# Channel totals of an NNMF convolution block: the last addition moves from TensorE to VectorE, and strip B's sum moves behind the first steps of the next run

## Chip, cores and metric

The kernel runs on all 8 cores of one Trainium2 chip. Each core works on one of the 8 images and the cores exchange nothing. The metric is the device time in microseconds (us) of the slowest core; lower is better. Engines are called by the names of the profile: PE (TensorE, the matrix engine), DVE (VectorE), ACT (ScalarE), POOL (GpSimd), SP (SyncE, which here issues DMAs).

## The reference, cut to what matters

```python
def body(i, h):
    recon = conv_transpose2d(h, w, padding, groups)
    ratio = x / (recon + EPS)
    h = h * conv2d(ratio, w, padding, groups)
    h = h / (h.sum(axis=1, keepdims=True) + EPS)
    return h
lax.fori_loop(0, 25, body, h0)
```

Image 96 x 56 x 56, 4 groups of 24 channels, 3 x 3 taps. A layer norm stands ahead of the loop, and a layer norm and a two-layer perceptron behind it. The convolutions of the loop's 25 iterations run from 46.7 to 855.7 us of the 916.8 us span.

## The kernel before

**Layout.** The 56 image rows lie in 14 slots of 4 rows: each of the 128 partitions is one of 4 rows of a slot (32 partitions, of which 24 are channels of a group), and the free dimension is the slot and the column. The 14 slots are cut into two strips, A and B, of 7 slots, so one group of one strip is a tile of 128 x 392 numbers, a "plane", called here A0 to A3 and B0 to B3. For the transposed convolution strip B takes 8 slots (128 x 448).

**One iteration.** For each plane TensorE makes the transposed convolution in f16: `h` is split into a high part and a low part, and six "high" steps (`transposed_high`, line 423) and three "low" steps (`transposed_low`, line 430) go into one PSUM bank. Every step is a pair of matmuls (line 419) on both halves of the array. ScalarE makes a seed of 1/recon by logarithm and exponential (lines 644 and 650), VectorE refines it (`newton`, line 883), GpSimd multiplies it with x (`xseed_step`, line 355), and VectorE forms the ratio (`ratio`, line 889). ScalarE copies the ratio of strip B one row on (`copy_ratio`, lines 659 and 660), DMAs do so for strip A. TensorE then makes the convolution in f32 (`conv`, line 458, three pairs of matmuls; the profile shows each f32 matmul as two records), and VectorE multiplies the result into `h` (`product`, line 897).

**The channel totals,** where the change is. For every strip the four products have to be summed over all 96 channels. GpSimd adds planes 0, 1 and 2 into the tile `usum` (`partial_sum`, lines 363 and 366); TensorE multiplies `usum` with a matrix of -1 and, in the same PSUM group, plane 3 of `h` (`channel_sum`, lines 466 and 470). ScalarE makes a seed of the inverse (`sum_seed`, lines 589 and 592), VectorE refines it in two instructions (`channel_inverse`, lines 904 and 907) and scales the four planes (`normalise`, line 910).

**The planes go back.** ScalarE rounds each plane to f16 into `h_even` (`high_part`, line 670); GpSimd makes the low part (`low_part`, line 371); the copies one row down and up into `h_odd` are made by VectorE for the high part (`shift_down` line 916, `shift_up` line 920; for planes A0 and A3 by ScalarE, lines 676 and 680) and by DMAs of SP for the low part (`shift_low`, lines 300 and 301).

**Order.** It is written out by hand, one list for each engine; an engine takes its list in order, and semaphores tie the lists together. TensorE runs: strip B's sum of the iteration before, the transposed steps of A (high A0, high A1, low A0, high A2, low A1, high A3, low A2, low A3), those of B0 to B3, then `conv` B0, A0 to A3, strip A's sum, `conv` B1 to B3. VectorE runs, at the turn of an iteration: `product` A1 to A3, the first half of strip A's inverse, `product` B1, its second half, and then planes of A normalised between the products and copies.

Of the kernel before, what the change touches and what calls it, by code (L numbers as in the profile page):

```python
# [12 lines left out]
GROUPS = 4  # L13
# [23 lines left out]
A, B = range(STRIPS)  # L37
# [8 lines left out]
def nth(it, g):  # L46

    return it * GROUPS + g + 1


def build_nnmf_block(nc, x_shifted, x_phases, w_taps, ln_params, w1, b1, w2, b2, out):
    f32, f16 = mybir.dt.float32, mybir.dt.float16
    ALU = mybir.AluOpType
# [15 lines left out]
    with ExitStack() as ctx:  # L69
# [3 lines left out]
        def sem(name):  # L73
            return ctx.enter_context(nc.semaphore(name))

        def strip_sems(name):
            return [sem(f"{name}_a"), sem(f"{name}_b")]
# [15 lines left out]
        usum = sb("usum", [128, SLOTS, W])  # L93
# [8 lines left out]
        negones = sb("negones", [128, 128])  # L102
# [36 lines left out]
        def channel_bank(s):  # L139
            return bank(GROUPS * s + GROUPS - 2, h_size(s))  # L140
# [19 lines left out]
        def h_slots(s):  # L160
            return slice(H_CUT[s], H_CUT[s + 1])
# [10 lines left out]
        def h_plane(s, g):  # L172
            return h[:, g, h_slots(s), :]
# [58 lines left out]
        lo_shifted = plane_sems("lo_shifted")  # L232
        part_done = [sem("part_done_a"), sem("part_done_b")]
        chan_done = [sem("chan_done_a"), sem("chan_done_b")]
        log_done = sem("log_done")
        norm_seed_ready = sem("norm_seed_ready")
        norm_step = sem("norm_step")
# [158 lines left out]
        def _(pe):  # L396
# [28 lines left out]
            def transposed_high(it, s, g):  # L425
                if it > 0 and s == A and g in BY_ACT:
                    pe.wait_ge(hi_by_act, (it - 1) * len(BY_ACT) + BY_ACT.index(g) + 1)
                elif it > 0:
                    pe.wait_ge(hi_by_dve[s], shifted_by_dve(it - 1, s, g))
                transposed_steps(it, s, g, range(0, HIGH_STEPS))  # L430
# [16 lines left out]
                                         start=n == 0, stop=n == HIGH_STEPS - 1, skip_group_check=True)  # L447
                last.then_inc(recon_done[s], 1)

            def conv(it, s, g):  # L450
                pe.wait_ge(r_by_act, nth(it, g))
                if s == A:
                    pe.wait_ge(r_by_dma[g], (it + 1) * SHIFT_DMA)
                a, e = H_CUT[s], H_CUT[s + 1]
                dst = conv_bank(s, g)
                for kx in range(3):
                    for tile, src in ((0, r_even), (64, r_odd)):
                        last = pe.matmul(dst[tile:tile + 64], wt_c[:, g, kx, :, :].rearrange("p a b -> p (a b)"),  # L458
                                         src[:, g, a:e, kx:kx + W],
                                         start=kx == 0, stop=kx == 2, skip_group_check=True)  # L460
                last.then_inc(conv_done[s], 1)

            def channel_sum(it, s):
                pe.wait_ge(part_done[s], (it + 1) * 2)
                for tile in (0, 64):
                    pe.matmul(channel_bank(s)[tile:tile + 64], negones[:, tile:tile + 64], usum[:, h_slots(s), :],  # L466
                              start=True, stop=False, skip_group_check=True)
                pe.wait_ge(u_ready[s], nth(it, GROUPS - 1))
                for tile in (0, 64):
                    last = pe.matmul(channel_bank(s)[tile:tile + 64], negones[:, tile:tile + 64],  # L470
                                     h_plane(s, GROUPS - 1), start=False, stop=True, skip_group_check=True)
                last.then_inc(chan_done[s], 1)
# [41 lines left out]

            for it in range(N_ITER):
                if it > 0:
                    channel_sum(it - 1, B)
                    transposed_high(it, A, 0)
                    transposed_high(it, A, 1)
                    transposed_low(it, A, 0)  # L520
                    transposed_high(it, A, 2)
                    transposed_low(it, A, 1)
                    transposed_high(it, A, 3)
                    transposed_low(it, A, 2)
                    transposed_low(it, A, 3)
                    for g in range(GROUPS):
                        transposed_high(it, B, g)
                        transposed_low(it, B, g)
                conv(it, B, 0)
                for g in range(GROUPS):  # L530
                    conv(it, A, g)
                channel_sum(it, A)
                conv(it, B, 1)
                conv(it, B, 2)
                if it == LAST:
                    y_mean(A)
                conv(it, B, 3)
# [212 lines left out]
        def _(dve):  # L750
# [141 lines left out]
            def product(it, s, g):  # L892
                dve.wait_ge(conv_done[s], nth(it, g))
                if it == 0:
                    dve.tensor_scalar(h_plane(s, g), conv_bank(s, g), h_fill, None, ALU.mult).then_inc(u_ready[s], 1)
                else:
                    dve.tensor_tensor(h_plane(s, g), h_plane(s, g), conv_bank(s, g), ALU.mult)\  # L897
                        .then_inc(u_ready[s], 1)

            def channel_inverse(it, s, between=None):  # L900

                total, seed_of_it = channel_bank(s), norm_strip(norm, s, h_size(s))
                dve.wait_ge(norm_seed_ready, norm_seed_rank(it, s) + 1)
                step(dve.scalar_tensor_tensor(total, total, -EPS * H_SCALE, seed_of_it, ALU.add, ALU.mult))  # L904
                if between:
                    between()
                step(dve.scalar_tensor_tensor(total, total, 2.0, seed_of_it, ALU.add, ALU.mult))  # L907

            def normalise(it, s, g):
# [3 lines left out]
            def shift_down(it, s, g):  # L913
                a, e = H_CUT[s], H_CUT[s + 1]
                dve.wait_ge(hi_ready[s], nth(it, g))
                dve.tensor_copy(h_odd[64:128, g, 0, a:e, 2:2 + W], h_even[0:64, g, 0, a:e, 2:2 + W])

            def shift_up(it, s, g):
                a, e = H_CUT[s], H_CUT[s + 1]
                dve.tensor_copy(h_odd[0:64, g, 0, a + 1:e + 1, 2:2 + W], h_even[64:128, g, 0, a:e, 2:2 + W])\  # L920
                    .then_inc(hi_by_dve[s], 1)

            def shift_high(it, s, g):
                shift_down(it, s, g)
                shift_up(it, s, g)
# [6 lines left out]
            for it in range(N_ITER):  # L932
                newton(it, A, 0)
                if it > 0:
                    newton(it, A, 1)
                    shift_high(it - 1, B, 3)
                ratio(it, A, 0)
                newton(it, B, 0)
                ratio(it, B, 0)
                if it == 0:  # L940
                    conv_weights()
                    newton(it, A, 1)
                ratio(it, A, 1)
                newton(it, B, 1)
                if it == 0:
                    ratio(it, B, 1)
                    normalise_x(A, 2)
                    normalise_x(B, 2)
                    newton(it, A, 2)
                else:  # L950
                    newton(it, A, 2)
                    ratio(it, B, 1)
                ratio(it, A, 2)
                if it == 0:
                    normalise_x(A, 3)
                    normalise_x(B, 3)
                newton(it, A, 3)
                ratio(it, A, 3)
                newton(it, B, 2)
                ratio(it, B, 2)  # L960
                product(it, B, 0)
                product(it, A, 0)
                newton(it, B, 3)
                ratio(it, B, 3)
                for g in range(1, GROUPS):
                    product(it, A, g)
                if it == LAST:
                    channel_inverse(it, A)
                else:
                    channel_inverse(it, A, between=lambda: product(it, B, 1))  # L970
                    normalise(it, A, 0)
                    product(it, B, 2)
                    normalise(it, A, 1)
                    normalise(it, A, 2)
                    product(it, B, 3)
                    shift_down(it, A, 1)
                    normalise(it, A, 3)
                    shift_up(it, A, 1)
                    shift_down(it, A, 2)
                    channel_inverse(it, B)  # L980
                    shift_up(it, A, 2)
                    normalise(it, B, 0)
                    normalise(it, B, 1)
                    normalise(it, B, 2)
                    shift_high(it, B, 0)
                    normalise(it, B, 3)
                    shift_high(it, B, 1)
                    shift_high(it, B, 2)
# [69 lines left out]
```

## Time and profile before

| what | value |
|---|---|
| median of 3 runs | 918.88 us (918.48 to 921.03) |
| the profiled execution | 918.56 us, its span 916.8 us on core 5 |
| PE busy | 879.0 us (96%) |
| DVE busy | 670.4 us (73%) |
| ACT busy | 563.0 us (61%) |
| POOL busy | 486.6 us (53%) |
| granted clock of TensorE, mean of core 5 | 0.988 |

The span is the time from the first to the last instruction of the slowest core; 1.8 us of the profiled time lie outside it. Busy means that an instruction was running on the engine. Matmuls overlap in the pipeline, so a busy PE can still be waiting at places. The times in the rows below are microseconds from the span's start.

### The profile page before, as it was taken

What the parts mean: (1) busy time and instruction counts of PE and PEld (TensorE: products, weight loads), DVE (VectorE), ACT (ScalarE), POOL (GpSimd) and SP (SyncE); (2) the same over time, 40 slices, a digit from 0 to 9 for tenths busy, and PEclk for the clock granted to TensorE, in tenths of its full rate; (3) what the DMA queues carried; (4) which work ended last, traced back from release to release, by engine and by line L of the source; (5) the groups of instructions that cost most, each with busy time, mean ns of one, the idle gap of its engine ahead of it and who ended that gap; (6) DMA issues with size and microseconds to landing.
All of it is one profiled execution on the core that took longest, in us unless ns stands there. A gap on an engine that the chain in (4) does not pass through costs nothing.

```text
span 916.8 us, 17280 instructions; the slowest of 8 cores (911.7 to 916.8 us)
## 1 busy us (share of the span) xinstructions
PE 879.0 (96%) x6636; PEld 420.2 (46%) x6636; DVE 670.4 (73%) x1303; ACT 563.0 (61%) x1064; POOL 486.6 (53%) x512
## 2 busy tenths in 40 slices
PE   7779999999999999999999999999999999999688
PEld 4434445444544544544454454445445445444234
DVE  6868768767877876877787787778778768777731
ACT  3738567556756856765675675567568557656252
POOL 2237556556655755655675565566557556556000
PEclk9989999999999999999999999999999999999898
DMA  4032113112212211211221121122122112112142
GB/s 114 11 95 72 33 42 73 43 35 67 56 38 54 71 35 41 72 48 41 59 60 40 47 72 39 43 64 56 37 54 72 35 39 73 48 38 61 70 151 77
DMA packets 58627, 52.14 MB, mean 57 GB/s; under 512 B 16208, under 2 KB 58288, under 8 KB 58416
## 3 DMA queue, kind: packets, MB, share of 16 engines
q1 hardware_dynamic: 52320, 48.32, 20.7%
q10 hardware_dynamic: 6224, 2.71, 1.2%
q8 instruction: 52, 0.85, 0.4%
q14 instruction: 31, 0.25, 0.1%
HBM read 6.63 MB, written 4.42 MB: 12 GB/s over the span
## 4 chain that ended last, share of the span: by engine, by line
PE 80%; ACT 5%; DMA 5%; DVE 5%; POOL 2%; issue 2%; SPq 1%; POOLq 0%; DVEq 0%
PE ps L458 41%; PE ps L419 26%; PE ps L470 4%; PE ps L466 3%; PE ps L405 3%; DMA h_odd<-h_even 3%; ACT norm L589 2%; ACT norm L592 1%; DVE ps L907 1%; DVE ps L904 1%; PE ps L572 1%; DMA xn<-in_x_shifted_dram 1%; POOL h_even L371 1%; PE ps L557 1%; DMA n_scratch<-xn 1%
## 5 line engine op out<-in xcount | busy, mean ns | idle before, releaser
L458 PE MATMUL ps<-r_even,wt_c 128*64 128x392 f32 x1200 | 406.4, 494 | 5.6 <-ACT r_odd L660 3.7
L458 PE MATMUL ps<-r_odd,wt_c 128*64 128x392 f32 x1200 | 406.4, 494 | 0.0
L419 PE MATMUL ps<-h_odd,wt_t 128*64 128x392 f16 (+1 forms) x1728 | 326.0, 345 | 6.0 <-DMA h_odd<-h_even 3.6
L419 PE MATMUL ps<-h_even,wt_t 128*64 128x392 f16 (+1 forms) x1728 | 326.0, 345 | 0.0
L355 POOL TENSOR_TENSOR xseed<-xn,seed 128x392 f32<-128x392 f32 (+1 forms) x200 | 214.7, 1090 | 102.9 <-ACT seed L650 92.2
L458 PEld LDWEIGHTS ps<-r_even,wt_c 128*64 128x64 f32 x1200 | 162.1, 136 | 217.3 <-issue 192.1
L419 PEld LDWEIGHTS ps<-h_odd,wt_t 128*64 128x64 f16 x1728 | 183.9, 109 | 143.4 <-DVE h_odd L920 16.4
L371 POOL TENSOR_TENSOR h_even<-h,h_even 128x392 f16<-128x392 f32 x192 | 167.5, 888 | 70.4 <-ACT h_even L670 69.8
L419 PEld LDWEIGHTS ps<-h_even,wt_t 128*64 128x64 f16 x1728 | 183.9, 109 | 0.2
L458 PEld LDWEIGHTS ps<-r_odd,wt_c 128*64 128x64 f32 x1200 | 161.9, 136 | 12.6 <-issue 12.5
L897 DVE TENSOR_TENSOR h<-h,ps 128x392 f32<-128x392 f32 x192 | 105.3, 559 | 84.9 <-PE ps L458 84.8
L889 DVE SCALAR_TENSOR_TENSOR r_even<-ps,xseed 128x392 f32<-128x392 f32 x200 | 117.0, 595 | 35.1 <-POOL xseed L355 31.7
L363 POOL TENSOR_TENSOR usum<-h 128x392 f32<-128x392 f32 x50 | 50.8, 1016 | 155.3 <-DVE h L897 147.6
L670 ACT ACTIVATE h_even<-h 128x392 f16<-128x392 f32 x192 | 96.0, 525 | 47.1 <-DVE h L910 46.3
L589 ACT ACTIVATE norm<-ps,guard 128x392 f32<-128x392 f32 (+1 forms) x56 | 33.0, 590 | 140.2 <-PE ps L470 129.6
L644 ACT ACTIVATE seed<-ps,guard 128x392 f32<-128x392 f32 (+1 forms) x200 | 117.8, 600 | 1.6
L883 DVE SCALAR_TENSOR_TENSOR ps<-ps,seed 128x392 f32<-128x392 f32 x200 | 114.6, 595 | 0.8
L650 ACT ACTIVATE seed<-seed 128x392 f32<-128x392 f32 (+1 forms) x200 | 107.9, 551 | 4.8
L910 DVE SCALAR_TENSOR_TENSOR h<-h,ps 128x392 f32<-128x392 f32 x200 | 105.3, 558 | 2.7
L659 ACT ACTIVATE r_odd<-r_even 64x392 f32<-64x392 f32 x100 | 53.1, 531 | 40.7 <-DVE r_even L889 39.4
L366 POOL TENSOR_TENSOR usum<-usum,h 128x392 f32<-128x392 f32 x50 | 50.8, 1017 | 40.0 <-DVE h L897 36.6
L904 DVE SCALAR_TENSOR_TENSOR ps<-ps,norm 128x392 f32<-128x392 f32 x50 | 28.7, 574 | 55.6 <-ACT norm L592 54.1
(77 smaller groups left out, 644.5 us busy)
## 6 DMA issues: line engine op xcount, KB each, us to landing
h_odd<-h_even SPq DMA_DIRECT2D x384, 52.5 KB, 2.0
r_odd<-r_even SPq DMA_DIRECT2D x100, 101.5 KB, 2.1
r_odd<-r_even SPq DMA_DIRECT2D x100, 87.0 KB, 2.2
x_res<-in_x_phases_dram SPq DMA_DIRECT2D x1, 1568.0 KB, 6.8
y_scratch<-h SPq DMA_DIRECT2D x2, 784.0 KB, 7.6
n_scratch<-xn SPq DMA_DIRECT2D x2, 784.0 KB, 5.1
m_n<-n_scratch SPq DMA_DIRECT2D x8, 147.0 KB
m_y<-y_scratch SPq DMA_DIRECT2D x8, 147.0 KB
```

The source lines that it names most:

```text
L355: pool.tensor_tensor(seed_plane(xseed, g, s), xn_plane(s, g), seed_plane(seed, g, s), ALU.mult)\
L371: pool.tensor_tensor(low, h_plane(s, g), high, ALU.subtract).then_inc(lo_ready[s], 1)
L419: last = pe.matmul(dst[tile:tile + 64], wt_t[:, w_part, g, kx, :, :] .rearrange("p a b -> p (a b)"), src[:, g, h_part, a:e, col:col + W], ...
L458: last = pe.matmul(dst[tile:tile + 64], wt_c[:, g, kx, :, :].rearrange("p a b -> p (a b)"), src[:, g, a:e, kx:kx + W], start=kx == 0, stop ...
L644: act.activation(seed_plane(seed, g, s), recon_bank(s, g), ACT.Ln, bias=guard[:, eps:eps + 1], scale=-1.0).then_inc(recon_logged[s], 1)
L650: act.activation(dst, dst, ACT.Exp, scale=-1.0).then_inc(seed_ready[s], 1)
L659: act.activation(r_odd[0:64, g, h_slots(B), 1:1 + W], r_even[64:128, g, h_slots(B), 1:1 + W], ACT.Copy)
L670: act.activation(h_even[:, g, 0, h_slots(s), 2:2 + W], h_plane(s, g), ACT.Copy)\
L883: dve.scalar_tensor_tensor(prod, prod, -eps, seed_plane(seed, g, s), ALU.add, ALU.mult)\
L889: dve.scalar_tensor_tensor(r_even[:, g, r_slots(s), 1:1 + W], recon_bank(s, g), 2.0, seed_plane(xseed, g, s), ALU.add, ALU.mult).then_inc( ...
L897: dve.tensor_tensor(h_plane(s, g), h_plane(s, g), conv_bank(s, g), ALU.mult)\
L910: dve.scalar_tensor_tensor(h_plane(s, g), h_plane(s, g), H_SCALE, channel_bank(s), ALU.mult, ALU.mult).then_inc(h_ready[s], 1)
```

## The change

Before, TensorE sums `usum` (planes 0 to 2) and plane 3 in one PSUM group: two pairs of f32 matmuls for each strip. Now VectorE first adds plane 3 into `usum` (the new function `total`, line 914 of the changed kernel, one addition of two 128 x 392 f32 tiles that both lie in SBUF), and TensorE runs one pair of matmuls on the finished `usum` (`channel_total`, line 470). Strip A's sum no longer stands between `conv` A3 and `conv` B1 but ahead of the last tap of `conv` B1. Strip B's sum no longer stands ahead of the next iteration's transposed steps but behind the six high steps of A0. VectorE's list changes with it: `product` B1 stands ahead of both halves of strip A's inverse, and the copies of planes A1 and A2 are no longer taken apart by other work. The sums of the last iteration's strip B, and the work on ScalarE, GpSimd and SP, are as before.

```diff
-            def conv(it, s, g):
+            def conv(it, s, g, between=None):
...
                 for kx in range(3):
+                    if kx == 2 and between:
+                        between()
...
+            def channel_total(it, s):
+
+                pe.wait_ge(total_done[s], it + 1)
+                for tile in (0, 64):
+                    last = pe.matmul(channel_bank(s)[tile:tile + 64], negones[:, tile:tile + 64], usum[:, h_slots(s), :],
+                                     start=True, stop=True, skip_group_check=True)
+                last.then_inc(chan_done[s], 1)
...
                 if it > 0:
-                    channel_sum(it - 1, B)
                     transposed_high(it, A, 0)
+                    channel_total(it - 1, B)
                     transposed_high(it, A, 1)
...
-                channel_sum(it, A)
-                conv(it, B, 1)
+                conv(it, B, 1, between=lambda: channel_total(it, A))
...
-            def channel_inverse(it, s, between=None):
+            def total(it, s):
+                strip = usum[:, h_slots(s), :]
+                dve.wait_ge(part_done[s], (it + 1) * 2)
+                dve.wait_ge(u_ready[s], nth(it, GROUPS - 1))
+                dve.tensor_tensor(strip, strip, h_plane(s, GROUPS - 1), ALU.add).then_inc(total_done[s], 1)
+
+            def channel_inverse(it, s):
...
-                if between:
-                    between()
...
+                total(it, A)
                 if it == LAST:
                     channel_inverse(it, A)
                 else:
-                    channel_inverse(it, A, between=lambda: product(it, B, 1))
+                    product(it, B, 1)
+                    channel_inverse(it, A)
                     normalise(it, A, 0)
                     product(it, B, 2)
                     normalise(it, A, 1)
                     normalise(it, A, 2)
                     product(it, B, 3)
-                    shift_down(it, A, 1)
+                    total(it, B)
+                    shift_high(it, A, 1)
                     normalise(it, A, 3)
-                    shift_up(it, A, 1)
-                    shift_down(it, A, 2)
+                    shift_high(it, A, 2)
                     channel_inverse(it, B)
-                    shift_up(it, A, 2)
                     normalise(it, B, 0)
```

VectorE, from `product` B3 to the first `normalise` of strip B, before (916 and 920 are the copies, 910 `normalise`, 904 and 907 the inverse):

```order
L897 TENSOR_TENSOR h<-h,ps 128x392 [waits conv_done_b]
L916 COPY h_odd<-h_even 64x7x56 [waits hi_ready_a]
L910 SCALAR_TENSOR_TENSOR h<-h,ps 128x392
L920 COPY h_odd<-h_even 64x7x56
L916 COPY h_odd<-h_even 64x7x56 [waits hi_ready_a]
L904 SCALAR_TENSOR_TENSOR ps<-ps,norm 128x392 [waits norm_seed_ready]
L907 SCALAR_TENSOR_TENSOR ps<-ps,norm 128x392 [waits norm_step]
L920 COPY h_odd<-h_even 64x7x56 [waits norm_step]
L910 SCALAR_TENSOR_TENSOR h<-h,ps 128x392 x3
```

The same place in the changed kernel, whose line numbers are other ones (907 `product`, 914 `total`, 930 and 934 the copies, 924 `normalise`, 920 and 921 the inverse):

```order
L907 TENSOR_TENSOR h<-h,ps 128x392 [waits conv_done_b]
L914 TENSOR_TENSOR usum<-usum,h 128x392 [waits u_ready_b,part_done_b]
L930 COPY h_odd<-h_even 64x7x56 [waits hi_ready_a]
L934 COPY h_odd<-h_even 64x7x56
L924 SCALAR_TENSOR_TENSOR h<-h,ps 128x392
L930 COPY h_odd<-h_even 64x7x56 [waits hi_ready_a]
L934 COPY h_odd<-h_even 64x7x56
L920 SCALAR_TENSOR_TENSOR ps<-ps,norm 128x392 [waits norm_seed_ready]
L921 SCALAR_TENSOR_TENSOR ps<-ps,norm 128x392 [waits norm_step]
L924 SCALAR_TENSOR_TENSOR h<-h,ps 128x392 [waits norm_step]
```

The addition stands in front of all that follows `product` B3; `normalise` A3 no longer parts the two copies of A1, and all four copies stand ahead of strip B's inverse.

TensorE at the end of `conv` B3, before (458 `conv`, 466 and 470 the sum, 419 a high step of A0):

```order
L458 MATMUL ps<-r_odd,wt_c 64x392
L466 MATMUL ps<-usum,negones 64x392 [waits part_done_b]
L466 MATMUL ps<-usum,negones 64x392
L470 MATMUL ps<-h,negones 64x392 [waits u_ready_b]
L470 MATMUL ps<-h,negones 64x392
L419 MATMUL ps<-h_odd,wt_t 64x392 [waits hi_by_act]
L419 MATMUL ps<-h_even,wt_t 64x392
```

In the changed kernel strip B's sum follows the last of the twelve matmuls of high A0 (420 is a transposed step, 470 the sum), and high A1 follows it:

```order
L420 MATMUL ps<-h_odd,wt_t 64x392
L420 MATMUL ps<-h_even,wt_t 64x392
L470 MATMUL ps<-usum,negones 64x392 [waits total_done_b]
L470 MATMUL ps<-usum,negones 64x392
L420 MATMUL ps<-h_odd,wt_t 64x392 [waits hi_by_dve_a]
L420 MATMUL ps<-h_even,wt_t 64x392
```

The sum has one pair of matmuls in place of two, waits for VectorE alone, and has moved past the high steps of A0.

## Rows read from the trace of the kernel before

**Rows 1.** The page, part 1: busy time, share of the span, instructions.

```profile
PE 879.0 (96%) x6636; PEld 420.2 (46%) x6636; DVE 670.4 (73%) x1303; ACT 563.0 (61%) x1064; POOL 486.6 (53%) x512
```

**Rows 2.** The chain of waits around 400 to 445 us: start, duration, engine, line.

```profile
399.95 0.54 ACT norm L592
...
432.36 0.54 ACT norm L592
...
434.14 0.28 DVE h_odd L920
...
434.47 10.54 PE ps L419 x109
```

**Rows 3.** Timeline of PE: start, duration, line, out<-in, count, [idle before <-releaser].

```profile
422.51 0.83 PE L466 MATMUL ps<-usum,negones 128*64 128x392 f32 x4
423.34 0.88 PE L470 MATMUL ps<-h,negones 128*64 128x392 f32 x4
424.05 0.49 PE L458 MATMUL ps<-r_even,wt_c 128*64 128x392 f32 x1
...
431.52 0.34 PE L419 MATMUL ps<-h_odd,wt_t 128*64 128x392 f16 x1
...
432.61 0.36 PE L419 MATMUL ps<-h_odd,wt_t 128*64 128x392 f16 x1
```

**Rows 4.** Timeline of DVE, same turn of an iteration.

```profile
422.72 0.56 DVE L897 TENSOR_TENSOR h<-h,ps 128x392 f32<-128x392 f32 x1 [1.41 <-PE ps L458]
425.45 0.57 DVE L904 SCALAR_TENSOR_TENSOR ps<-ps,norm 128x392 f32<-128x392 f32 x1 [2.16 <-ACT norm L592]
...
426.79 0.57 DVE L907 SCALAR_TENSOR_TENSOR ps<-ps,norm 128x392 f32<-128x392 f32 x1
...
428.22 0.56 DVE L897 TENSOR_TENSOR h<-h,ps 128x392 f32<-128x392 f32 x1 [0.26 <-PE ps L458]
...
430.19 0.56 DVE L897 TENSOR_TENSOR h<-h,ps 128x392 f32<-128x392 f32 x1 [0.47 <-PE ps L458]
430.79 0.89 DVE L916 COPY h_odd<-h_even 64x392 f16<-64x392 f16 x1
...
432.29 0.27 DVE L920 COPY h_odd<-h_even 64x392 f16<-64x392 f16 x1
...
434.44 1.51 DVE L910 SCALAR_TENSOR_TENSOR h<-h,ps 128x392 f32<-128x392 f32 x3
```

**Rows 5.** Timeline of POOL, same turn.

```profile
428.86 1.01 POOL L366 TENSOR_TENSOR usum<-usum,h 128x392 f32<-128x392 f32 x1 [0.89 <-DVE h L897]
429.83 2.55 POOL L371 TENSOR_TENSOR h_even<-h,h_even 128x392 f16<-128x392 f32 x3
```

**Rows 6.** Timeline of POOL and DVE ahead of the loop, line 854 against line 355.

```profile
39.61 1.03 POOL L355 TENSOR_TENSOR xseed<-xn,seed 128x392 f32<-128x392 f32 x1 [34.43 <-ACT seed L650]
...
39.85 1.27 DVE L854 SCALAR_TENSOR_TENSOR xn<-xn,norm 128x448 f32<-128x448 f32 x1
...
48.99 1.09 DVE L854 SCALAR_TENSOR_TENSOR xn<-xn,norm 128x392 f32<-128x392 f32 x2
...
49.63 1.34 POOL L355 TENSOR_TENSOR xseed<-xn,seed 128x392 f32<-128x392 f32 x1 [4.44 <-DVE xn L854]
```

**Rows 7.** DMA issue of low B0 by SP; first low step of B0; page, part 6.

```profile
437.06 0.58 SPq L301 DMA_DIRECT2D h_odd<-h_even  x1
...
439.22 0.36 PE L419 MATMUL ps<-h_odd,wt_t 128*64 128x448 f16 x1
...
h_odd<-h_even SPq DMA_DIRECT2D x384, 52.5 KB, 2.0
```

**Rows 8.** Timelines of DVE, ACT and PEld where the last ratio reaches conv A3.

```profile
451.05 0.62 DVE L889 SCALAR_TENSOR_TENSOR r_even<-ps,xseed 128x448 f32<-128x448 f32 x1
...
452.25 0.58 ACT L660 ACTIVATE r_odd<-r_even 64x448 f32<-64x448 f32 x1
...
452.88 0.13 PEld L458 LDWEIGHTS ps<-r_even,wt_c 128*64 128x64 f32 x1 [0.45 <-ACT r_odd L660]
```

More of the change, by code:

```diff
@@ L234, in build_nnmf_block @@
         chan_done = [sem("chan_done_a"), sem("chan_done_b")]
+        total_done = strip_sems("total_done")
         log_done = sem("log_done")
```

## The prediction

> **What bounds the kernel now.** I read the page's busy times first. PE is busy 96% of the span and DVE 73% [rows 1], which invites the short answer: take a quarter of the sums' matmul pairs off PE and the kernel is that much shorter. The second view, the chain of waits, says otherwise. At every turn of an iteration the chain leaves PE: it runs through ACT's seed of strip B's total, DVE's inverse and a copy into `h_odd`, and only then back to PE [rows 2]. The same step of that chain (ACT, line 592) starts at 399.95 and 432.36, so one iteration takes 32.41 us. Third, the end of the iteration: the last ratio leaves DVE at 451.67, ACT has copied it at 452.83, and only then does PE load the weights of `conv` A3, after 0.45 us of idle time put down to that copy [rows 8]. So PE waits for DVE's list at least once in each iteration, though busy 96%. A copy one row on that DVE makes is 0.27 us long when it runs alone and 0.89 us while POOL makes low parts [rows 4, 5]. Hence the question is not how much PE is spared, but when DVE comes to strip B's first `normalise`, which now starts at 434.44 [rows 4]; all that follows on DVE keeps its order.
>
> **Strip A, PE.** I keep the turn's clock and hold `conv` A3 where it is. PE's sum of strip A began at 422.51, its second half waited for `product` A3 until 423.34, and `conv` B1 began at 424.05 [rows 3]. Now `conv` B1 begins at 422.51. Its first two taps take 4 times 0.33 us (a strip's `conv` of six records takes 1.98 us), to 423.83. DVE ends `product` A3 at 423.28 as before; `total` A starts 0.03 later and is taken at 0.56 us, as the other 128 x 392 f32 instructions of two inputs [rows 4]; nothing of POOL stands beside it, since POOL's next addition waits for `product` B1. It ends at 423.87, PE hears of it 0.06 us later (423.28 to 423.34 before), and waits 0.10 us. The one pair left takes 0.71 us (423.34 to 424.05), the last tap 0.66, and `conv` B2 begins at 425.30 in place of 426.03: **PE is 0.73 us ahead**, the 0.83 us of the removed first half less the 0.10.
>
> **Strip A, DVE.** The total itself comes 0.59 us later (423.93 for 423.34), so the inverse starts at 426.04 in place of 425.45. The halves of an inverse lie 0.60 us apart. With `product` B1 no longer between them, `normalise` A0 starts at 427.24, and `product` B2 0.48 us behind it (three instructions in 1.51 us) at 427.73, 0.49 earlier than before. POOL's second addition and its low parts start 0.49 us earlier too [rows 5]: low A0 runs from 429.34 to 430.19, 0.85 us each.
>
> **Strip B, the term that decides.** `product` B3 follows PE: 429.46 to 430.02. Behind it now stands `total` B, from 430.05. It has two inputs in SBUF, and POOL is in low A0. The nearest rows are of line 854, which also reads two SBUF tiles. Started in the middle of a POOL addition that ended at 40.64, it ended at 41.12, 0.48 us later for 448 columns [rows 6], so 0.42 for 392. By that, `total` B ends no earlier than 430.19 + 0.42 = 430.61, which is also its undisturbed end. The other way round, a POOL instruction of 1.03 us that came up while line 854 ran took 1.34 us and ended 0.89 us behind it [rows 6]: it is held, and ends its own length less 0.14 us after DVE's end. So low A1 ends at 430.61 + 0.71 = 431.32, and low A2 at 432.17. The copies of A1 come next. The one in the trace that met a low part ended 0.15 us behind it (431.68 against 429.83 + 1.70 = 431.53) [rows 4, 5]. So the copy down ends at 431.47, and the copy up, which before stood behind `normalise` A3 and ran clear in 0.27 us, starts at 431.50 inside low A2 and ends at 432.32. Then `normalise` A3 to 432.91, the two copies of A2, clear of POOL (low A3 needs `normalise` A3), to 433.51, the inverse of B from 433.54, and `normalise` B0 at 434.74, **0.30 us later than before** (434.44). The total of B is no longer what it waits for: its sum can start at 430.67, and by strip A's lag from the sum to the inverse (423.34 to 425.45, 2.11 us) the seed is there at 432.78. Late next is DVE's own list.
>
> **Does the 0.30 pass through?** On PE: the DMA of low B0 was issued at 437.06 and lands some 2.0 us on, and PE came to low B0 at 439.22 [rows 7], so 0.16 us of slack cover half of it there; what PE has gained ahead of this point ends in waits, the longest of about 1.0 us ahead of high A1 (from 430.67 + 0.71 to 432.38). On DVE: the list from `normalise` B0 to the last ratio is as before, and PE's `conv` A3 already waits for that ratio [rows 8]. I let all of it pass. 24 iterations have such a turn: 24 x 0.30 = 7.2 us. The last iteration only has strip A's total 0.59 us later, with its whole tail behind it: 0.6. Nothing is taken for the two PE pairs spared in an iteration: the idle time ahead of high A1 and low B0 takes them up. Sum +7.8 us on 918.56, the profiled execution's own time (0.32 under the median of 918.88): **926.4 us**.
>
> **Bounds of the unknown hold.** If `total` B and POOL's low parts don't hold each other at all, low A1 and A2 end at 431.04 and 431.89, the copies of A1 at 431.19 and 432.04, and `normalise` B0 starts at 434.46: +0.02, so 24 x 0.02 + 0.6 = 1.1, 919.7 us. If POOL's low A1 takes its turn ahead of the waiting `total` B, that ends at 431.04 + 0.42 = 431.46, low A2 at 432.17, the copies of A1 at 432.32 and 432.62, and `normalise` B0 starts at 435.04: +0.60, 933.6 us. I take the value between, since in the trace a DVE instruction that waited came ahead of POOL's next one (the copy ended 0.15 us behind the second of three low parts, not behind the third).
>
> **Rivals.** *The spared matmuls count (faster).* If the copies of A1 ran clear of POOL, 0.30 us each with the gap, DVE would be through with them and with A2's at 432.40, and would wait for the seed of B until 432.78; `normalise` B0 would start at 433.98, 0.46 earlier: 24 x -0.46 + 0.6 = -10.4, 908.2 us. For it speaks PE's 96%; against it the 0.89 us copy, with POOL in three low parts in a row at just that time. It decides from the point where the copy up of A1 ends before 432.02. Chance 0.13. *No hold:* 919.7 us, no change that can be told; line 854 speaks against it; 0.14. *The waiting POOL instruction is held whole:* POOL ends its full 0.85 us behind `total` B, low A1 at 431.46 and low A2 at 432.31, the copies of A1 at 431.61 and 432.46, `normalise` B0 at 434.88, +0.44: 24 x 0.44 + 0.6 = 11.2, 929.8 us; 0.12. The Trainium skill ("SBUF — State Buffer", who interferes with whom) states it so: a VectorE instruction with two SBUF inputs contends with a GpSimd instruction that reads SBUF, and whichever comes second blocks fully. The row of line 355 shows 0.14 us less than a full block, and I go by the row. *POOL goes first:* 933.6 us, 0.11.
>
> **How the numbers follow.** The forecast has the remaining 0.50, with a range of its own from 922 to 930. The range of 918 to 935 takes in both bounds and leaves out the faster rival, 0.13, and little else. About 0.3%, 2.8 us, is what a measurement of this kernel can tell from no change. Faster by more: 0.13. Within it: 0.14, the case without a hold. Slower by more: 0.50 + 0.12 + 0.11 = 0.73.
>
> **What would show it.** Right, if in the changed kernel's trace (1) the step from one turn to the next is about 32.7 us; (2) the copies of A1 (lines 930 and 934) both take 0.8 us or more behind `total` B, and `total` B itself stays near 0.56; (3) PE waits about 1 us for line 934 ahead of high A1, and its busy share falls; (4) DVE's inverse of B (line 920) starts right behind a copy and no longer waits for ACT. Steps (2) and (4) are wrong if the inverse still waits for ACT's seed: then the faster rival holds. If `total` B takes 1.3 us, POOL goes first. If the period stays at 32.4 with (2) and (4) in place, the 0.30 did not pass through.

## The result and the profile after

The changed kernel takes **933.52 us** (median) against 918.85 us of the kernel before in the same session: ratio 1.0149, 95% interval 1.0126 to 1.0172, so 11.6 to 15.8 us slower. The forecast was 926.4 us with a range of 918 to 935: the sign and the range hold, the size is too small by about half. Medians here and below are of all executions of a kernel, ratios and intervals of those in the fast state alone. The profiled execution took 932.76 us, its span 931.0 us on core 5.

The page of the changed kernel, part 1, answers to [rows 1]:

```profile
PE 857.9 (92%) x6440; PEld 404.6 (43%) x6440; DVE 709.3 (76%) x1352; ACT 565.1 (61%) x1064; POOL 495.8 (53%) x512
```

PE has 21 us less work and the kernel is 14 us longer; what was spared has become waiting. Timeline of VectorE in one turn, the same as in [rows 4] but 5.07 us later (`product` A3 at 427.79 in place of 422.72). Line numbers are those of the changed kernel:

```profile
427.79 0.56 DVE L907 TENSOR_TENSOR h<-h,ps 128x392 f32<-128x392 f32 x1 [1.41 <-PE ps L461]
428.46 0.57 DVE L914 TENSOR_TENSOR usum<-usum,h 128x392 f32<-128x392 f32 x1
...
431.19 0.57 DVE L920 SCALAR_TENSOR_TENSOR ps<-ps,norm 128x392 f32<-128x392 f32 x1
...
434.62 0.56 DVE L907 TENSOR_TENSOR h<-h,ps 128x392 f32<-128x392 f32 x1 [0.23 <-PE ps L461]
435.29 0.57 DVE L914 TENSOR_TENSOR usum<-usum,h 128x392 f32<-128x392 f32 x1
435.88 0.84 DVE L930 COPY h_odd<-h_even 64x392 f16<-64x392 f16 x1
436.73 0.83 DVE L934 COPY h_odd<-h_even 64x392 f16<-64x392 f16 x1
...
438.77 0.57 DVE L920 SCALAR_TENSOR_TENSOR ps<-ps,norm 128x392 f32<-128x392 f32 x1
...
439.99 0.56 DVE L924 SCALAR_TENSOR_TENSOR h<-h,ps 128x392 f32<-128x392 f32 x1
```

Timeline of POOL beside it (372, the low parts), to be held against [rows 5]:

```profile
434.49 2.94 POOL L372 TENSOR_TENSOR h_even<-h,h_even 128x392 f16<-128x392 f32 x3
```

`total` B takes its plain 0.57 us; it is POOL that is held: three low parts took 2.55 us before and take 2.94. Both copies of A1 now run inside them, 0.84 and 0.83 us. Timeline of PE (470 the sum, 420 the first step of high A1) and of ACT (the exponential that ends the seed of B):

```profile
435.91 0.88 PE L470 MATMUL ps<-usum,negones 128*64 128x392 f32 x4
...
437.62 0.36 PE L420 MATMUL ps<-h_odd,wt_t 128*64 128x392 f16 x1 [0.83 <-DVE h_odd L934]
```

```profile
437.45 0.53 ACT L602 ACTIVATE norm<-norm 128x392 f32<-128x392 f32 x1
```

PE waits 0.83 us for the copy up of A1. The seed is there at 437.98 and VectorE starts the inverse at 438.77, 0.79 us later: the inverse no longer waits for it. The waits of the whole run for copies and low DMAs (engine, line, releaser; total, times, longest), before:

```profile
PEld ps L419 <- DVE h_odd L920: 16.4, 42, 0.5
...
PEld ps L419 <- DMA h_odd<-h_even: 9.3, 18, 1.4
```

and in the changed kernel:

```profile
PEld ps L420 <- DVE h_odd L934: 44.8, 41, 1.5
...
PEld ps L420 <- DMA h_odd<-h_even: 29.4, 48, 1.9
...
PE ps L420 <- DVE h_odd L934: 22.0, 34, 0.8
```

A turn is counted here from one `product` A3 to the next. Over all cores and turns the shortest rose from 32.40 to 32.84 us and the median from 32.42 to 32.89; the 24 turns together took 782.6 us before and 794.0 now (mean of the cores): 11.4 us. From the last `product` A3 to the end it is 2.4 us longer, the stretch up to the first 0.7 shorter: 13.1 us in all.

### The profile page after: what moved, and what is told of

It is laid out like the page before. It is cut to its first block, busy times and chain, and to the rows that moved or that the text cites. A ratio compares the mean times of both kernels' runs of the same rounds, so it can differ in the third digit from the quotient of the medians.

```text
span 931.0 us, 16962 instructions; the slowest of 8 cores (924.4 to 931.0 us)
## 1 busy us (share of the span) xinstructions
PE 857.9 (92%) x6440; PEld 404.6 (43%) x6440; DVE 709.3 (76%) x1352; ACT 565.1 (61%) x1064; POOL 495.8 (53%) x512
## 4 chain that ended last, share of the span: by engine, by line
PE 63%; DVE 15%; DMA 9%; ACT 5%; POOL 4%; issue 2%; SPq 1%; DVEq 0%; POOLq 0%
PE ps L461 41%; PE ps L420 15%; DMA h_odd<-h_even 6%; DVE h L924 3%; DVE h_odd L934 3%; DVE h_odd L930 3%; PE ps L406 3%; POOL h_even L372 3%; PE ps L470 2%; DVE usum L914 1%; DVE h L907 1%; ACT h_even L680 1%; POOL xseed L356 1%; PE ps L582 1%; DVE ps L921 1%
## 5 line engine op out<-in xcount | busy, mean ns | idle before, releaser
L420 PE MATMUL ps<-h_odd,wt_t 128*64 128x392 f16 (+1 forms) x1728 | 333.1, 346 | 36.7 <-DVE h_odd L934 22.0
L420 PE MATMUL ps<-h_even,wt_t 128*64 128x392 f16 (+1 forms) x1728 | 333.0, 346 | 0.0
L420 PEld LDWEIGHTS ps<-h_odd,wt_t 128*64 128x64 f16 x1728 | 179.4, 109 | 197.8 <-DVE h_odd L934 44.8
L372 POOL TENSOR_TENSOR h_even<-h,h_even 128x392 f16<-128x392 f32 x192 | 176.7, 936 | 82.4 <-ACT h_even L680 81.9
L420 PEld LDWEIGHTS ps<-h_even,wt_t 128*64 128x64 f16 x1728 | 179.3, 109 | 0.6
L934 DVE COPY h_odd<-h_even 64x392 f16<-64x392 f16 x144 | 80.4, 558 | 2.0
```

What stands on the lines that cost most here:

```text
L372: pool.tensor_tensor(low, h_plane(s, g), high, ALU.subtract).then_inc(lo_ready[s], 1)
L420: last = pe.matmul(dst[tile:tile + 64], wt_t[:, w_part, g, kx, :, :] .rearrange("p a b -> p (a b)"), src[:, g, h_part, a:e, col:col + W], ...
```

## Experiments

Theory of the list (VectorE's): the time is set by when VectorE comes to strip B's first `normalise`, and what delays it is two copies of A1 back to back inside POOL's low parts. Rival: the added 0.57 us of work on VectorE counts as such. Each kernel ran beside the kernel before on the same chip (918.2 to 919.6 us there). Below, "period" is the turn that most turns of a kernel share or come down to.

### Which part of the change costs

**e1**, the changed kernel with the copies parted as before:

```diff
-                    shift_high(it, A, 1)
+                    shift_down(it, A, 1)
                     normalise(it, A, 3)
-                    shift_high(it, A, 2)
+                    shift_up(it, A, 1)
+                    shift_down(it, A, 2)
                     channel_inverse(it, B)
+                    shift_up(it, A, 2)
```

> The changed kernel with its two additions, but the copies of A1 and A2 parted by other work as they were before (copy down A1, normalise A3, copy up A1, copy down A2, B's inverse, copy up A2). List theory (the copies of A1, issued back to back, each end only with one of POOL's low parts, and B's inverse stands behind them): the copy up of A1 still ends at 432.49 on the turn's clock, but normalise A3 is done beside low A2, so that B's inverse waits for its seed, at about 432.95 (2.17 us behind the end of total B at 430.78, as strip A shows), and normalise B0 starts at about 434.46, +0.02 against before: a period near 32.4 and 918 to 923 us. Added-work rival (the two additions of 0.67 us a turn with their gaps are the cost): as the changed kernel, 930 to 935 us.

Measured 926.34 us, ratio 1.0060 [1.0036, 1.0083]. The period is 32.43, +0.02 as the list gives it, so of the 0.46 us that the change adds to a turn the copies' order is nearly all. But the median turn is 32.63, and the ratio stands for 5.5 us over the kernel before where the list gives 1.1 (24 x 0.02 + 0.6): half a miss.

**e2**, the kernel before with that order alone, nothing added and nothing taken off PE (the reverse edit on the old list).

> The kernel before, without any addition on VectorE and with TensorE's order as before; only the copies of A1 and A2 on VectorE stand back to back ahead of B's inverse, as in the change. List theory: copy down A1 430.79 to 431.68, copy up from 431.71 inside low A2 (to 432.38), so to 432.51; normalise A3 to 433.10, the copies of A2 to 433.70, inverse at 433.73, normalise B0 at 434.94 in place of 434.44: +0.50, 24 times: +12 us, about 931 us, the whole loss of the change without its additions. Added-work rival: nothing is added and one copy is taken out from behind the inverse (0.30 us), so 911 to 919 us.

Measured 927.64 us, 1.0088 [1.0060, 1.0117], period 32.90: +0.49 us in a turn without one added instruction. The loss needs no addition. The whole time rose by 8 us and not by the 12 expected: the mean turn lies 0.07 us over the period here and 0.20 in the kernel before.

**e4**, the changed kernel with a second addition of the same size behind `total` B, whose result nobody reads (one of its inputs lies in PSUM, so it tests the added time and not a second hold of POOL):

```diff
                     total(it, B)
+                    dve.tensor_tensor(work[:, R_CUT[B]:R_CUT[B] + h_size(B), :], h_plane(B, 3), conv_bank(B, 3), ALU.add)
```

> The changed kernel with one more VectorE addition right behind total B (plane B3 plus its PSUM bank, into a tile that nothing reads), 0.56 us more on VectorE in each turn. List theory: the extra instruction ends at about 431.3, still ahead of the end of POOL's low A1 (431.52), for which the copy down of A1 waits in any case; so nothing moves: within 0.3% of the changed kernel, 931 to 937 us. Added-work rival: 24 x 0.5 = +12 us, about 946 us.

Measured 934.86 us, 1.0166 [1.0130, 1.0201], shortest turn 32.85 as in the changed kernel. Groups of VectorE's instructions, times executed, busy us, mean ns, idle us just ahead of them:

```profile
L914 DVE TENSOR_TENSOR usum<-usum,h 128x392 f32<-128x392 f32 x49 | 27.8, 567 | 5.1
L993 DVE TENSOR_TENSOR work<-h,ps 128x392 f32<-128x392 f32 x24 | 13.3, 556 | 0.0
```

13.3 us more on VectorE's list move the time by less than the intervals: the list waits for POOL's low A1 anyway. The rival (946) is out.

**e8**, strip B's half alone, strip A's sum left on PE.

> Strip B's half alone: total B on VectorE, one pair of PE behind high A0, copies back to back as in the changed kernel; strip A's sum on PE as before. PE is then not 0.65 us ahead at product B3, so product B3 ends where it did, at 430.75 on the turn's clock, and total B comes up while POOL's low A1 runs. List theory with the held addition: total B takes 1.1 us in place of 0.57, both copies of A1 are stretched behind it, normalise B0 starts 1.1 us later than before, period 33.5 us, 24 x 1.1 = 27, 946 us (940 to 950). Rival, halves add up (strip A's half costs nothing, so strip B's has the whole 14 us): 931 to 935. Rival, only the 0.6 us of the added instruction counts, less nothing: 24 x 0.6, 933. Rival, the spared pair counts and nothing else: under 919.

Measured 946.98 us, 1.0307 [1.0288, 1.0326], shortest turn 33.49. VectorE's timeline:

```profile
440.06 0.56 DVE L908 TENSOR_TENSOR h<-h,ps 128x392 f32<-128x392 f32 x1 [0.47 <-PE ps L461]
440.73 1.12 DVE L915 TENSOR_TENSOR usum<-usum,h 128x392 f32<-128x392 f32 x1
441.88 0.83 DVE L933 COPY h_odd<-h_even 64x392 f16<-64x392 f16 x1
```

Without strip A's 0.65 us of lead `total` B comes up inside low A1 and is itself held, 1.12 us for 0.57. One copy behind it is stretched, not both as expected (the copy up ran in 0.27 us), yet the period came out at the 33.5 expected. Half the change is twice as bad as the whole: strip A's half is what keeps strip B's clear of POOL.

**e3**, strip A's half alone, strip B's sum left on PE at its old place and the copies parted.

> Only strip A's half of the change: VectorE completes strip A's total, TensorE sums it ahead of the last tap of conv B1, product B1 stands ahead of A's inverse; strip B's sum, its two pairs and the order of the copies as before. List theory: PE is 0.65 us ahead at conv B3 as in the changed kernel; product B3 ends at 430.11, the sum of B is free to follow it at 430.17 (before 430.81), the copies of A1 are each alone or behind low A1, the seed of B is there at 432.28, normalise B0 starts at about 433.8, 0.63 earlier than before: 24 x -0.63 + 0.6, about 904 us. Added-work rival: one addition in place of two, so half of the loss, about 926 us. A bound by PE alone: the removed pair and its wait, 0.65 a turn, also about 903: against the list theory it tells nothing, but PE's idle time in the trace does.

Measured 918.50 us, 0.9999 [0.9980, 1.0018]: a clear miss. VectorE did as expected (`normalise` B0 at 433.81 of the turn's clock for 434.44, -0.63), and single turns came down to 31.83 us, yet the median was 32.49. Chain and waits of e3:

```profile
429.20 3.57 DMA h_odd<-h_even
432.77 0.04 issue
432.82 7.68 PE ps L420 x78
```

```profile
PEld ps L420 <- DMA h_odd<-h_even: 31.5, 55, 1.5
```

PE waits for the DMAs of the low parts, above all ahead of low A3: its weight loads stand idle there for 0.79 us in the median turn of all cores, 0.05 in the kernel before. The list set the time only as long as those DMAs were in time.

### Where the gain of e3 went

First theory: SP issues eight low DMAs of strip A back to back, 0.6 us each, and the last is late. **e5** takes one off it:

```diff
+                if (s, g) != (A, 3):
                     sp.dma_start(h_odd[0:64, g, 1, a + 1:e + 1, :], h_even[64:128, g, 1, a:e, :])\
                         .then_inc(lo_shifted[s][g], 16)
...
                     shift_up(it - 1, 3)
+                    shift_low_up(it - 1, 3)
```

(`shift_low_up` waits for low A3 and issues the same DMA from ACT.)

> Strip A's half alone, as in e3, and the second DMA of low A3 is issued by ACT behind its last copy of A3, in place of SP. In e3 VectorE's normalise B0 came 0.63 us earlier than in the kernel before, yet the time stood still: SP issued the eight low DMAs of strip A back to back, 0.6 us each, only 0.30 us earlier at the last, and PE waited 0.69 us ahead of low A3 in the median turn. Queue theory: SP's issuing was that limit. The last DMA of A3 is then issued some 0.7 us earlier, the wait ahead of low A3 goes, and the turn follows VectorE's list: period 31.8 us, 24 x -0.63 + 0.6 = -14.5, 905 us (902 to 910). Rival, PE's own work or the landing of the DMAs, not their issue, is the limit: 916 to 920, with the wait ahead of low A3 still there. Rival, the issue holds ACT's copy of B0 back by 0.5 us: normalise B0 as in e3, but low B0 later, 914 to 922.

Measured 915.45 us, 0.9972 [0.9953, 0.9992]. That is 3 us of the 14 hoped for. The second DMA of A3 was issued 0.65 us earlier than in e3 as meant (434.04 on the turn's clock for 434.69), but PE's idle time ahead of low A3 was still 0.50 us: SP's queue doesn't explain it. The records of the landings gave another theory. A pair of low DMAs is told complete by 32 signals, 16 for each DMA. In the kernel before, 1,228 of 1,536 pairs were complete 2.5 to 3.0 us after the first issue, nearly all within 2.67; 308 were after 3.0 to 4.3. In 187 of these, one or two of the 32 signals came late and the others in time; in 94, SP's second issue was itself held, 1.58 us behind the first in the median (0.50 to 0.65 in nine pairs of ten); the other 27 are of neither kind. The page's list of DMA queues (packets, MB, share) names another user of the 16 DMA engines; of the changed kernel:

```profile
q8 instruction: 51, 0.84, 0.4%
q14 instruction: 32, 0.26, 0.1%
```

These are loads of instructions, 16 KB each on q8, some 1.1 us long, and 8 KB each on q14. In the kernel before all 308 late pairs had a load of either queue beside them (running between 0.3 and 2.5 us behind the first issue; 295 of them one of q8), as had 160 pairs that were not late; of the 1,068 pairs without one, none was late. A load on q8 comes each time PE has gone through 256 records (mean 256.3; matmuls, weight loads and the four waits in a turn that stand by themselves in PE's list). The Trainium skill ("Advanced Engine Details and Errata", ISA Cache) gives 16 KB, 256 instructions, as the piece in which an engine's code is held; the trace agrees, with 16 KB a load and 256.3 records between two. A turn has 516 PE records before, 500 in the changed kernel and 508 in e3 and e5, so that two loads fall in each turn and drift, 4 records earlier, 12 later and 4 later in each turn. Before, they lay beside B3 in three turns of four, where PE has time (a late pair lands near 443.7 of the turn's clock, PE comes to low B3 at 444.46); in e3 they went over A1 and A2 to A3, where it has none.

**e6** (e1) and **e7** (the changed kernel), each with the DMA moved to ACT as in e5:

> Both totals on VectorE and the copies parted as before (e1), and the second DMA of low A3 issued by ACT as in e5. In e1 the shortest period was 32.43 us, 0.02 more than before, as VectorE's list gives it, but the mean turn was longer, with PE waiting for low DMAs in some turns. Queue theory: those waits come from SP's queue of low DMAs and go or shrink: mean period near 32.45, 24 x 0.02 + 0.6 + tail 1 = 2 over the kernel before, 921 us (918 to 923). Rival, the rest of e1 has another cause (the additions themselves beside POOL, PE's pair): 925 to 928, as e1.

> The changed kernel, with the second DMA of low A3 issued by ACT as in e5. List theory: the turn is set by VectorE's list from total B over the two copies of A1 that POOL's low parts stretch; the median period stays at 32.87 us and the time at 930 to 934, at most the 2 to 3 us less that irregular turns with a late low A3 cost. Rival, the changed kernel's loss is mostly the wait for low DMAs (their records stand ahead of 48 weight loads): it falls to 919 to 925.

Measured 923.41 us, 1.0049 [1.0032, 1.0066], and 932.09 us, 1.0130 [1.0105, 1.0155]. e7 is as the list has it; e6 lies just above the first of its two expectations, with a late pair of A3 still in 28 of 192 turns (61 in e1).

### The instruction loads by themselves

**e9** and **e10** are e5 with one narrow matmul more in a turn, whose result the next one overwrites (4 records, so 512 in a turn: the loads stand still), and narrow ones ahead of the loop, 11 in e9 and 44 in e10, whose number sets where they stand:

```diff
+            for _ in range(11):
+                pe.matmul(ps[0:64, 0:8], negones[:, 0:64], negones[:, 0:8], start=True, stop=True)
...
             def channel_sum(it, s):
                 pe.wait_ge(part_done[s], (it + 1) * 2)
+                for _ in range(1 if s == B else 0):
+                    pe.matmul(channel_bank(s)[0:64, 0:1, :], negones[:, 0:64], usum[:, h_slots(s).start:h_slots(s).start + 1, :],
+                              start=True, stop=True, skip_group_check=True)
```

> The kernel of e5 with one narrow matmul more in each turn, whose result the next matmul overwrites, and 11 narrow ones ahead of the loop. In the traces so far the DMA engines fetch 16 KB of instructions each time PE has gone through 256 records (matmuls and weight loads); a low DMA whose issue lies from 1.0 us behind to 1.5 us ahead of the start of such a load landed 2.3 to 4.2 us after it, any other 2.0 us. A turn of e5 has 508 PE records, so the loads come 4 records later in each turn and reached A1, A2 and then A3 in nearly all turns. With one f32 matmul more a turn has 512 records and the loads stand still; the 11 ahead put them at about 427.7 and 441 us of the turn's clock, between the DMAs that PE waits for. Load theory: low A3 lands in time in nearly all turns, the period is 31.8 us throughout, 24 x -0.62 + 0.6 = -14.3, 905 us (903 to 909). Rival, e5's loss lies in the landing of DMAs as such or in PE's own work: 914 to 917 as e5.

> The same kernel as e9 in the loop, instruction for instruction; ahead of the loop stand 44 narrow matmuls in place of 11, 132 PE records more. The instruction loads then come at about 435 us of the turn's clock in every turn, beside the second DMA of low A3, and again near 449. Load theory: low A3 lands 1.2 to 2 us late in nearly every turn and PE waits 0.7 to 1.3 us ahead of it: period 32.5 to 33.1, and the time 15 to 30 us over e9's, 920 to 935; of this up to 4 us may be the head, where the matmuls ahead of the loop stand in front of the first sums. Rival, the loads' place doesn't matter: e9's time, plus up to 4 us.

Measured **907.18 us**, 0.9862 [0.9845, 0.9879], and 926.68 us, 1.0086 [1.0070, 1.0102]: 19.5 us between two kernels with the same loop. Not all of it is the loads' place: the 33 more narrow matmuls make the stretch up to the first `product` A3 5.8 us longer (66.05 for 60.25, mean of the cores; up to 4 expected). The 24 turns take 766.0 and 781.2 us, and these 15.2 us are the loads. Nine turns of ten in e9 took 31.89 to 31.91 us; in e10 the median is 32.52. Pairs of A3 that took over 3.0 us: none and all of 192; PE's weight loads stand idle ahead of low A3 for 0.05 and 0.82 us in the median. In e9 the pairs of B3 are late in every turn, where PE has time. The waits of e9, then of e10:

```profile
PEld ps L421 <- DVE h_odd L947: 14.8, 24, 0.6
...
PEld ps L421 <- DMA h_odd<-h_even: 1.5, 7, 0.4
```

```profile
PEld ps L421 <- DMA h_odd<-h_even: 24.9, 27, 2.2
...
PE ps L421 <- DMA h_odd<-h_even: 14.7, 25, 1.8
```

The chain of e10 in one turn, and its DMA queues from 438.0 to 442.5 us:

```profile
438.73 3.96 DMA h_odd<-h_even
442.69 0.04 issue
442.73 3.41 PE ps L421 x33
```

```profile
q1 hardware_dynamic: 400, 0.27, 25.0%
q10 hardware_dynamic: 80, 0.05, 4.9%
q8 instruction: 1, 0.02, 2.1%
```

The first DMA of A3 is issued at 438.73, one load falls beside the pair, and PE starts low A3 4.00 us later. In e9 the chain of the same part of a turn holds no DMA at all:

```profile
431.96 3.88 PE ps L421 x40
435.84 11.20 PE ps L462 x68
```

**e11**, the changed kernel with 512 records (three narrow matmuls in PE's wait behind `total` B) and 11 ahead:

> The changed kernel with three narrow matmuls more in each turn, in PE's wait behind total B, and 11 ahead of the loop: 512 PE records in a turn in place of 500, so that the instruction loads stand still, clear of the low DMAs as in e9. List theory: the irregular turns go, every turn takes the 32.87 us that VectorE's list sets, 24 x 0.46 + 0.6 + about 1 of tail = 12.6 over the kernel before less what its own irregular turns cost (0.2 x 24 = 5): 926 to 930. Rival, the changed kernel's loss comes from where the loads fall: 919 or less. Rival, the loads play no part: 932 to 935.

Measured 928.11 us, 1.0099 [1.0083, 1.0115]; three turns of four took 32.85 to 32.87 us. The irregular turns (longer than the period, mostly with a late pair) are gone and the list's 0.46 us a turn stays: that is the change's own price against the undisturbed turn of the kernel before, 32.41.

**e12**, e9 without the DMA on ACT:

> Strip A's half alone, all low DMAs issued by SP as in e3, with e9's 512 PE records in a turn and its 11 narrow matmuls ahead of the loop, so that the instruction loads stand clear of the low DMAs of strip A. Load theory alone: SP's second issue of A3 lay at 434.69 on the turn's clock in e3, lands 2.0 us later at 436.69, and PE comes to low A3 at 437.03 in e9; B0's second DMA lands at 438.76 and PE comes to low B0 at 438.71: at most 0.2 us of waiting in a turn, 907 to 912, and the issue by ACT was not needed. Queue theory as e5 put it, SP's issuing is a limit of its own: PE waits 0.3 us or more ahead of low A3 also with the loads clear, period 32.2 or more, 914 to 919.

Measured **906.81 us**, 0.9873 [0.9853, 0.9893], median turn 31.90. Its waits for low DMAs:

```profile
PEld ps L420 <- DMA h_odd<-h_even: 0.9, 3, 0.3
```

SP's queue was no limit; the loads alone had taken e3's gain. Strip A's half with the loads clear beats both kernels, by 11 to 12 us the one before and by some 26 the changed one. Not all of the 11 to 12 is strip A's half: the kernel before itself loses 24 x 0.20 = 4.8 us to irregular turns, and it wasn't run with its loads clear.

## Why the prediction was right, and where its size was off

The steps of the turn, on its clock (start, or start to end; medians over 18 turns of core 5):

```
step                 before           predicted        measured
total A              -                423.31 - 423.87  423.39 - 423.95
inverse A            425.45           426.04           426.12
product B2           428.22           427.73           427.81
low A0 (POOL)        429.83           429.34           429.42
product B3           430.19           429.46           429.54
total B              -                430.05 - 430.61  430.21 - 430.78
low A1, end          431.55           431.32           431.52
copy up A1, end      432.56           432.32           432.49
inverse B            432.92           433.54           433.70
normalise B0         434.44           434.74           434.92
```

- **The deciding term held in kind.** The two copies of A1 stand back to back in POOL's low parts, PE's lead ends in a wait for line 934 (0.83 us for the 1.0 told), its busy share fell, and the inverse of B starts behind a copy. Signs (2) to (4) came nearly as written; e1 and e2 show that it is the copies' order, and e4 that it isn't the added time.
- **The hold was sized right.** Low A1 ended 0.74 us behind `total` B; 0.71 was taken from line 854 against line 355 [rows 6]. The Trainium skill ("SBUF — State Buffer", who interferes with whom) has whichever comes second block fully, which would be 0.88 here; the trace doesn't agree, by 0.14 us. That the rival of a whole hold, 929.8, lies nearer to the result is due to the next point.
- **The step that missed: what lies between `product` and `total`.** I let a total start 0.03 us behind its product, as VectorE's instructions follow one another. It starts 0.10 to 0.11 behind, twice in a turn. So PE was 0.65 us ahead in place of 0.73 (0.08), `total` B another 0.07 late, and roundings and the low part 0.03: +0.48 for +0.30, and 24 x 0.18 = 4.3 us of the result. The chain of the changed kernel shows what stands there:

```profile
435.19 0.03 issue
435.22 0.02 DVEq L913
435.24 0.04 issue
435.29 0.57 DVE usum L914
```

  Between `product` and `total` stands a step of VectorE's queue: line 913, the wait for `product`'s own signal. I had not costed that step. Two waits alone don't make the difference: `ratio` has two as well, with a step of its own for POOL's signal (line 888), and in the kernel before it follows `newton` so:

```profile
448.25 0.62 DVE L883 SCALAR_TENSOR_TENSOR ps<-ps,seed 128x448 f32<-128x448 f32 x1
448.91 0.63 DVE L889 SCALAR_TENSOR_TENSOR r_even<-ps,xseed 128x448 f32<-128x448 f32 x1
```

  In all 624 cases in which line 888 had passed before `newton` ended, `ratio` starts 0.03 to 0.04 us behind `newton`, whose signal it awaits itself; all 376 totals start 0.10 to 0.11 behind `product`. So the added 0.07 us goes with a step that itself has to wait for the instruction just ahead. The two instructions differ in other things too, and no run had lines 912 and 913 the other way round: that the step is the cause is read from the chain and not tested. Sign (1), a period of 32.7, so came out as 32.87.
- **The tail.** 0.6 us was told for the last iteration. Strip A's steps there are 0.67 late as told, but the last loads of the stored strips land 1.0 to 1.4 us later on top, 2.4 us in all. Every run with strip A's half has 2.4 to 3.6 us there, e8 without it 0.6, e2 none. Why the loads land later was not tried.
- **Nothing for PE's spared pairs** held in the turns: with the loads still, e11's turns take the 32.87 us that VectorE's list gives, though PE has a pair less for each strip.
- **DMAs passed through as told, by luck.** I took landings at 2.0 us and let 0.30 pass. Irregular turns cost 0.20 us a turn before (mean 32.61 against 32.41) and 0.22 after (33.08 against 32.86), so they cancel in the difference; in e1 (0.32) and e3 (0.68) they don't, and both expectations missed by them and by the tail (3.4 and 3.2 us for 0.6).
- **Rivals.** *Faster* (908.2): out, the seed is 0.79 us early and the copies don't run clear. *No hold*: out, POOL's three low parts take 2.94 us. *POOL goes first*: out, `total` B takes 0.57 us; e8 shows the case in which it is held, 1.12 us.

## What to carry to other kernels

Where a list of instructions decides, moving one next to another engine's memory work can cost more than adding one: e2 lost 0.49 us a turn by order alone, e4 lost nothing by a whole instruction. Before an edit that adds or spares instructions in an unrolled loop is judged, look at where the loads of instructions fall in the turn and what is waiting for a DMA there, and give the loop a length at which they stand still, clear of it: in e10 they stand still too, at the wrong place. Cost a new instruction with its waits, not only its duration, and look which of them stands as a step by itself.

## What the runs showed of the hardware

- A load of 16 KB of instructions for PE can delay the kernel's own DMAs: a pair with one beside it was complete after 3.0 to 4.3 us in place of 2.5 to 2.67, as one or two of its 32 signals came late (187 of 308 late pairs) or SP's second issue was held (94). The place of the loads alone parts the 24 turns of e9 from those of e10, 766.0 and 781.2 us.
- A VectorE instruction of two SBUF inputs that starts inside a POOL one takes 1.12 us in place of 0.57 (e8); a POOL one of 0.88 us that comes up during `total` B takes 1.26. A copy of one row that meets a low part of POOL ends 0.13 us behind it, so that both copies of A1 take 0.83 us for 0.27 in the changed kernel; low A2, which comes up during the first of them, keeps its 0.88 us.
- A VectorE instruction whose wait for the signal of the instruction just ahead stands as a step by itself starts 0.10 us behind that instruction (`total`, 376 cases); with the same wait on the instruction itself and the other wait passed before, 0.03 (`ratio`, 624 cases).
